# A stack of four graph layers on one core: logarithms over eight slots, a compare-and-multiply sort, sums on other engines, packed dense layers

## The chip, the core and the metric

The kernel runs on one core of a Trainium2 chip. The metric is the time of one execution on the device in microseconds (us), lower is better. The engines are TensorE (PE, matmuls; its weight loads are listed as PEld), VectorE (DVE), ScalarE (ACT), GpSimd (POOL) and SyncE (SP), which here only issues transfers.

## What is computed

`x` is 128 graphs of 128 nodes with 64 features, `adj` 128 matrices of 128x128, about a quarter of their entries nonzero and all of those below 0.16. Ahead of each of four layers stands a layer norm and a ReLU, and each layer's result is added to `x`:

```python
h = jnp.maximum(_layernorm(x), 0.0);  x = x + L0(h, adj)
# L0: Chebyshev, z0 = h, z1 = adj@h, z2 = 2*adj@z1 - z0, z3 = 2*adj@z2 - z1, sum of zk @ theta[k]
h = jnp.maximum(_layernorm(x), 0.0);  x = x + L1(h, adj)
# L1: relu(D^-1/2 (adj + I) D^-1/2 (h @ kernel)), D the row sums of adj + I
h = jnp.maximum(_layernorm(x), 0.0);  x = x + L2(h, adj)
# L2: cos = (h @ h.T) / (|h_n||h_m| + 1e-7);  softmax(beta*cos + mask(cos < 0) + 10*adj) @ h
h = jnp.maximum(_layernorm(x), 0.0);  x = x + L3(h, adj)
# L3: e_k = exp(-10*(adj_ij - 0.1*k)**2), 150 of them;  ssp(v) = softplus(v) - log 2
#     w_ij = ssp(ssp(e @ W1 + b1) @ W2 + b2);  out_i = h_i * sum_j w_ij
```

The last layer is the costly one: two dense layers of 64 features for each of the 128x128x128 entries of `adj`. Since w depends on `adj_ij` alone, the entries that are zero share one value. The kernel computes it once and runs the dense layers over the nonzero entries only.

## The kernel before

**Tiles and periods.** Four graphs (G = 4) make a tile, 32 tiles in all. The work on a tile runs through a period of nine units (UNITS), and every engine has its instructions written out in this frame, with a hardware loop over two periods in the middle (`periods`). A unit is 1024 columns of the last layer. Per unit, ACT runs `exp1` (L617), `rbf` (L613), `log1` (L622) and `exp2` (L627), PE runs `layer1` (L840), `arg` (L830) and `layer2` (L848), DVE the two halves of `tree` (L1322, L1326), and POOL one `product` (L536).

**Sort and slots.** DVE sorts every row of `adj`, 56 places deep, in seven rounds: MAX8 takes the eight largest (L1125), MATCH_REPLACE8 sets them to zero (L1132, preceded by a MATCH_VALUE_LOAD that the profile lists as an instruction of its own). The rows are then ordered by their number of nonzero entries: POOL writes the counts on a diagonal (`count_diag`, L503), PE forms differences (`delta`), DVE counts the positive ones (`ranks`, L1195) and makes permutation matrices (`perms`), PE permutes (`rank_parts`, L924). So the later slots are full in few rows only, and BLOCKS lists how many slots have how many rows.

**The last layer's sums.** softplus is written as log(1 + exp v). The second logarithm is taken over products: `tree` adds the constant `einv` to exp(v) and multiplies pairs of slots, `product` multiplies two such products, so a logarithm (`log2`, L637, three instructions per tile) covers four slots. DVE adds seven slot groups (`sum_slots`, L1333), POOL adds the rest (`close_sums`, L541 and L545), and PE transposes and permutes back (`sT_mm`, `sperm`).

**Packing.** `layer1` has 64 rows of weights per matmul, the first on partitions 0 to 63 and the second on 64 to 127. `layer2` uses the 128x128 matrix `w2bd`, with W2 on its diagonal twice and zeros beside it. An fp32 matmul shows as two passes, so a group of two shows as x4.

**The other layers' steps** are placed between units by four tables of slots, PE_AT, ACT_AT, DVE_AT and POOL_AT: slot 4u+i of unit u, i = 0 and 1 ahead of `layer2`, the second half of `exp1`/`rbf`, and so on. A step that waits for a semaphore holds up all that stands behind it on its engine. Each layer norm is DVE (sum, centre: L1208, L1210), POOL (square, L494), DVE (sum, scale and epsilon: L1215, L1217), POOL (power, L498), DVE (L1221). The Chebyshev products are L872 and L881, the row sums of `adj` L887, the norms' outer product L968 with its mask from DVE (`norm_rows`, L1275), the dot products L974, and POOL forms 10*adj for the logits (L509) and a copy of h beside a column of ones (L523).

SP loads `adj` and `x` two tiles ahead, stores the finished tile (`store_out`), and keeps x3 and h4 in a scratch tensor (`store_x3`); its queue is in order. An alternative path for inputs beyond the sort's depth or the bounds on the values (`general`) is guarded by a flag and does not run here.

## Time and profile before

| | |
|---|---|
| median of 3 runs (lowest, highest) | 1530.24 us (1530.18, 1530.9) |
| profiled execution | 1529.8 us |
| its span, first to last instruction | 1528.0 us |
| PE busy | 1428.0 us, 93% |
| DVE busy | 1393.0 us, 91% |
| ACT busy | 1325.9 us, 87% |
| POOL busy | 738.5 us, 48% |
| mean granted clock of TensorE | 0.996 of 2.4 GHz |

The span is what the profiler sees; the time of the execution holds a little more around it. Busy time is that in which an engine has at least one instruction in flight. On PE the ends of matmuls are modelled, so what a group costs is read from start to start. A line number names a line of the kernel before.

### The profile page before, as it was taken

What the parts mean: (1) busy time and instruction counts of PE and PEld (TensorE: products, weight loads), DVE (VectorE), ACT (ScalarE), POOL (GpSimd) and SP (SyncE); (2) the same over time, 40 slices, a digit from 0 to 9 for tenths busy, and PEclk for the clock granted to TensorE, in tenths of its full rate; (3) what the DMA queues carried; (4) which work ended last, traced back from release to release, by engine and by line L of the source; (5) the groups of instructions that cost most, each with busy time, mean ns of one, the idle gap of its engine ahead of it and who ended that gap; (6) DMA issues with size and microseconds to landing.
All of it is one profiled execution on the core that took longest, in us unless ns stands there. A gap on an engine that the chain in (4) does not pass through costs nothing.

```text
span 1528.0 us, 32587 instructions
## 1 busy us (share of the span) xinstructions
PE 1428.0 (93%) x9135; PEld 814.8 (53%) x9135; DVE 1393.0 (91%) x5655; ACT 1325.9 (87%) x1767; POOL 738.5 (48%) x1009
## 2 busy tenths in 40 slices
PE   3899999999999999999999999999999999999995
PEld 2555555555555555555555555555555555555542
DVE  7699999989999998999999999898999989999864
ACT  1499999989989899898989989899898989989995
POOL 1344555455455454555455455454555455445443
PEclk9999999999999999999999999999999999999998
DMA  1000000000000000000000000000000000000000
GB/s 48 11 18 22 5 22 18 22 22 21 11 14 17 21 21 21 10 14 18 21 21 21 11 14 17 21 21 21 7 17 18 21 21 21 11 15 17 11 12 15
DMA packets 61828, 27.30 MB, mean 18 GB/s; under 512 B 36880, under 2 KB 61456, under 8 KB 61712
## 3 DMA queue, kind: packets, MB, share of 16 engines
q1 hardware_dynamic: 61712, 26.20, 6.1%
q14 instruction: 97, 0.79, 0.2%
q8 instruction: 19, 0.31, 0.1%
HBM read 13.60 MB, written 12.58 MB: 17 GB/s over the span
## 4 chain that ended last, share of the span: by engine, by line
PE 51%; issue 17%; DVE 14%; ACT 12%; POOL 6%; DVEq 0%; ACTq 0%; POOLq 0%
PE ps_v L848 18%; PE ps_v L840 10%; PE ps_a L872 4%; PE ps_a L881 4%; ACT wbuf L627 4%; PE ps_arg L830 3%; DVE srt_w L1132 3%; ACT hbuf L622 3%; DVE srt L1125 3%; POOL prod L536 2%; POOL rstd L498 2%; ACT sbuf L617 2%; ACT lq L637 2%; DVE t L1322 1%; PE ps_b L974 1%
## 5 line engine op out<-in xcount | busy, mean ns | idle before, releaser
L848 PE MATMUL ps_v<-hbuf,w2bd 128*128 128x512 f32 x1152 | 553.1, 602 | 18.5 <-ACT wbuf L627 18.5
L536 POOL TENSOR_TENSOR prod<-t 128x256 f32<-128x256 f32 x288 | 215.1, 747 | 314.6 <-DVE t L1326 314.6
L617 ACT ACTIVATE sbuf<-ps_v,b1c 128x1024 f32<-128x1024 f32 x288 | 327.2, 1136 | 29.0 <-PE ps_v L840 28.9
L627 ACT ACTIVATE wbuf<-ps_v 128x1024 f32<-128x1024 f32 x288 | 302.5, 1050 | 37.7 <-PE ps_v L848 36.7
L840 PE MATMUL ps_v<-ebuf,w1z 64*128 64x512 f32 x1152 | 327.1, 644 | 6.1 <-ACT sbuf L617 4.4
L622 ACT ACTIVATE hbuf<-sbuf 128x1024 f32<-128x1024 f32 x288 | 313.9, 1090 | 0.8
L848 PEld LDWEIGHTS ps_v<-hbuf,w2bd 128*128 128x128 f32 x1152 | 196.4, 190 | 166.2 <-issue 164.6
L494 POOL TENSOR_TENSOR sq<-xc 128x256 f32<-128x256 f32 x128 | 86.6, 677 | 346.4 <-DVE xc L1210 346.4
L1326 DVE SCALAR_TENSOR_TENSOR t<-wbuf,einv,t 128x512 f32<-128x512 f32 x288 | 226.1, 785 | 0.2
L830 PEld LDWEIGHTS ps_arg<-ranked,c16s 128*128 128x128 f16 x1792 | 82.8, 98 | 216.8 <-issue 193.3
L613 ACT ACTIVATE ebuf<-ps_arg 128x512 f32<-128x512 f32 x288 | 180.2, 626 | 6.3 <-PE ps_arg L830 6.3
L840 PEld LDWEIGHTS ps_v<-ebuf,w1z 64*128 64x128 f32 x1152 | 87.6, 185 | 162.7 <-ACT ebuf L613 86.4
L1132 DVE MATCH_REPLACE8 srt_w<-srt,srt_w 128x128 f32<-128x128 f32 x640 | 168.8, 273 | 0.0
L1125 DVE MAX8 srt<-srt_w 128x8 f32<-128x128 f32 x768 | 166.5, 279 | 0.4
L1322 DVE TENSOR_SCALAR t<-wbuf,einv 128x512 f32<-128x512 f32 x288 | 140.1, 487 | 22.9 <-ACT wbuf L627 21.2
L498 POOL TENSOR_TENSOR rstd<-var,expo 128x4 f32<-128x4 f32 x128 | 140.3, 1103 | 18.3 <-DVE var L1217 18.2
L637 ACT ACTIVATE lq<-prod 128x768 f32<-128x768 f32 (+2 forms) x96 | 139.6, 1454 | 3.0 <-POOL prod L536 3.0
L830 PE MATMUL ps_arg<-ranked,c16s 128*128 128x128 f16 (+6 forms) x1792 | 126.6, 202 | 0.0
L872 PE MATMUL ps_a<-th,hT 128*128 128x128 f32 x512 | 106.3, 300 | 16.4 <-ACT b3x L651 15.1
L872 PEld LDWEIGHTS ps_a<-th,hT 128*128 128x128 f32 x512 | 81.4, 195 | 53.1 <-issue 26.8
L545 POOL TENSOR_TENSOR sT<-sT,lq 128x8 f32<-128x8 f32 (+5 forms) x224 | 87.1, 389 | 17.7 <-POOL sT L545 0.2
L1333 DVE TENSOR_REDUCE sT<-lq 128x256 f32<-128x1792 f32 x32 | 64.4, 2013 | 2.7 <-ACT lq L637 2.7
(179 smaller groups left out, 2393.5 us busy)
## 6 DMA issues: line engine op xcount, KB each, us to landing
adj_t<-in_adj SPq DMA_DIRECT2D x32, 256.0 KB, 2.9
x_t<-in_x SPq DMA_DIRECT2D x32, 128.0 KB, 2.8
x_h<-x SPq DMA_DIRECT2D x32, 128.0 KB, 1.7
x_h<-h SPq DMA_DIRECT2D x32, 128.0 KB, 1.7
out<-ofin SPq DMA_DIRECT2D x32, 128.0 KB, 2.0
c32s<-in_table SPq DMA_DIRECT2D x1, 387.0 KB, 5.0
c16s<-in_table SPq DMA_DIRECT2D x1, 384.0 KB, 4.5
thin<-in_L_gnn_theta SPq DMA_DIRECT2D x2, 64.0 KB, 2.4
```

Source lines behind the costliest of these rows:

```text
L536: pool.tensor_tensor(prods[:, :, 128 * u:128 * u + 128], n[:, :, 0, :], n[:, :, 1, :], ALU.mult).then_inc(prod_done, 1)
L613: act.activation(e_of(j), ps_arg[:, :], ACT.Exp).then_inc(e_done, 1)
L617: act.activation(sbuf1[q][:, :], ps_v1[:, :], ACT.Exp, bias=b1c[:, 0:1]).then_inc(s1_done, 1)
L622: act.activation(hbuf[q][:, :], sbuf1[q][:, :], ACT.Ln, bias=1.0).then_inc(h_done, 1)
L627: act.activation(wbuf[q][:, :], ps_v2[:, :], ACT.Exp).then_inc(w_done, 1)
L830: m = pe.matmul(ps_arg[:, 128 * i + c:128 * i + c + r], c16s[:, H_ARGW + 128 * j:H_ARGW + 128 * j + 128], ranked[p][:, n, 0:r], start=True ...
L840: m = pe.matmul(ps_v1[:, 512 * i:512 * i + 512], w1z[k, i, :], e_of(u)[k, :], start=True, stop=True)
L848: m = pe.matmul(ps_v2[:, r], w2bd[:, :], hbuf[q][:, r], start=True, stop=True)
L872: return pe.matmul(ps_a[:, 128 * h:128 * h + 128], hT[:, h, :], w, start=True, stop=stop)
L1125: m = dve.max(srt[:, g, 8 * r:8 * r + 8], (srt_w if r else adj_t[p])[:, g, :])
L1132: m = dve.match_replace(srt_w[:, g, :], srt[:, g, 8 * r:8 * r + 8], (srt_w if r else adj_t[p])[:, g, :], 0.0)
L1326: dve.scalar_tensor_tensor(out=b, in0=w[:, :, 0:2, :], scalar=einv[:, 0:1], in1=a, op0=ALU.add, op1=ALU.mult)\
```

## The change

- `layer2` becomes four matmuls of 64x64, one for each quarter of the array: k picks the partitions of weights and input, o those of the output. Halves of the result change places, which `sperm` undoes.
- POOL multiplies the products of odd units into those of even ones, and within unit 8 three small pieces, so that a logarithm covers eight slots; `log2` has two instructions, of 2x256 and 2x380 columns. `sum_slots` goes; `close_sums` on POOL adds all.
- The sort removes by comparison: a value stays if it is less than the eighth largest, a SCALAR_TENSOR_TENSOR of (v < s) * v.
- DVE's `ranks` writes zeros and ones for four graphs in one instruction and PE counts them with a column of ones (`rank_mm`); `perms` reads the ranks from PSUM.
- The row sums of `adj` come as a 65th column of the second Chebyshev product. `row_sums` goes.
- The epsilon of the layer norms moves from DVE to POOL; the factor 1/64 goes into constants elsewhere. The second layer norm's output step goes: PE transposes the centred values, ACT applies the ReLU as it copies, and the scale is multiplied into the degree factor on POOL (`degree_scale`). `norm_rows` moves from DVE to POOL.
- 10*adj goes: SP loads `adj` a second time (`load_again`) and the factors are 0.1 on beta and 10 in the exponential. h is written beside its column of ones directly; its transposes are four of 64 rows instead of two of 128, and the dot products use 64 rows.
- The checks for the flag: maxima and counts are kept in small tensors in place of three checks with an accumulator.
- All four slot tables are new; two lines of them stand below.

```diff
-QH = COLS // 4
-LQ_PARTS = 3
+QF = 512
+QE, QG, QEND = QF, QF + 120, QF + 124
+QH = QF + 128
+LQ_PARTS = 2
...
-DVE_AT = {"lnA1": 0, "counts": 0, "lnB1": 1, "ln_var_A1": 2, "max0": 3, "ln_var_B1": 3, "remove0": 4,
...
+DVE_AT = {"counts": 0, "lnA1": 2, "lnB1": 3, "ln_var_A1": 6, "ranks": 7, "split_parts": 8, "ln_var_B1": 9,
...
+            def load_again(T, k, p):
+
+                upto(sp, logit_done, T - 1)
+                sp.dma_start(adj_c[p][:, :, :], adj[tile_slice(T)].rearrange("g i j -> i g j")).then_inc(adjc_in[p], 16)
...
             def ln_power(ln, v, a, o):
+                pool.wait_ge(ln["var"], v)
+                pool.tensor_tensor(a[:, :], a[:, :], eps4[:, :], ALU.add).then_inc(ln["vareps"], 1)
                 pool.wait_ge(ln["vareps"], v)
                 pool.tensor_tensor(o[:, :], a[:, :], expo[:, :], ALU.pow).then_inc(ln["rstd"], 1)
...
-            def adj_times_10(T, k, p):
-                pool.wait_ge(adj_in[p], 32 * (k + 1))
-                upto(pool, logit_done, T - 1)
-                pool.tensor_tensor(adj10[p][:, :, :], adj_t[p][:, :, :], ten[:, :].unsqueeze(2).broadcast_to([128, G, N]), ALU.mult)\
-                    .then_inc(adj10_done, 1)
...
+            def norm_rows(T, k, p):
+                pool.wait_ge(nT_done, T + 1)
+                pool.tensor_tensor(nTm[:, :, :], nT[:, :].unsqueeze(1).broadcast_to([G, G, 128]),
+                                   c32s[0:G, C_NMASK:C_NMASK + 512].rearrange("b (g m) -> b g m", g=G), ALU.mult)\
+                    .then_inc(nTm_done, 1)
...
             def product(t, u, q, prods):
 
-                pool.wait_ge(t2_done, UNITS * t + u + 1)
+                v = UNITS * t + u + 1
+                pool.wait_ge(t2_done, v)
                 if u == 0:
                     upto(pool, lq_done, LQ_PARTS * (t - 1))
-                n = t2[q]
-                pool.tensor_tensor(prods[:, :, 128 * u:128 * u + 128], n[:, :, 0, :], n[:, :, 1, :], ALU.mult).then_inc(prod_done, 1)
+                a, b = t2[q][:, :, 0, :], t2[q][:, :, 1, :]
+                j = slice(128 * (u // 2), 128 * (u // 2) + 128)
+                if u % 2 == 0:
+                    pool.tensor_tensor(prods[:, :, j], a, b, ALU.mult).then_inc(prod_done, 1)
+                else:
+                    upto(pool, fold_done, 5 * t + u // 2)
+                    pool.tensor_tensor(odd[:, :, :], a, b, ALU.mult).then_inc(prod_done, 1)
+                    pool.wait_ge(prod_done, v)
+                    r = 128 if u < 7 else 112
+                    j = slice(128 * (u // 2), 128 * (u // 2) + r)
+                    pool.tensor_tensor(prods[:, :, j], prods[:, :, j], odd[:, :, 0:r], ALU.mult).then_inc(fold_done, 1)
+                if u == 8:
+                    pool.wait_ge(prod_done, v)
+                    for o, x, c, r in ((QE, odd, 112, 16), (QE + 80, prods, QE + 112, 8), (QG, prods, QG + 4, 4)):
+                        m = pool.tensor_tensor(prods[:, :, o:o + r], prods[:, :, o:o + r], x[:, :, c:c + r], ALU.mult)
...
             def close_sums(T, k, p):
 
-                pool.wait_ge(sred_done, T + 1)
+                pool.wait_ge(lq_done, LQ_PARTS * (T + 1))
+                pool.tensor_tensor(lq[p][:, :, 0:256], lq[p][:, :, 0:256], lq[p][:, :, 256:512], ALU.add).then_inc(stail_step, 1)
+                upto(pool, sT_pe, T)
...
             def log2(T, k, p, i):
 
-                a, b = ((0, 3), (3, 7), (7, 9))[i]
-                act.wait_ge(prod_done, 9 * T + b)
-                upto(act, sred_done, T - 1)
+                a, b, n = ((0, 256, 2), (256, QEND, 5))[i]
+                act.wait_ge(fold_done, 5 * T + n)
                 upto(act, stail_step, TAIL * (T - 1))
-                o = lq[p][:, :, 0:7 * 128].rearrange("k h (r j) -> k h j r", j=7)[:, :, a:b, :] if i < 2 else \
-                    lq[p][:, :, 7 * 128:QH].rearrange("k h (j r) -> k h j r", j=2)
-                act.activation(o, prod[p][:, :, 128 * a:128 * b].rearrange("k h (j r) -> k h j r", j=b - a), ACT.Ln).then_inc(lq_done, 1)
+                act.activation(lq[p][:, :, a:b], prod[p][:, :, a:b], ACT.Ln).then_inc(lq_done, 1)
...
                 upto(act, dots_pe, T)
-                for e in range(2):
-                    m = act.copy(h2T[64 * e:64 * e + 64, e::2, :],
-                                 ps_b[64 * e:64 * e + 64, 0:256].rearrange("f (h n) -> f h n", h=2))
-                m.then_inc(h2T_done, 1)
+                act.copy(h2T[:, :, :].rearrange("f g n -> f (g n)"), ps_b[0:F, :]).then_inc(h2T_done, 1)
...
             def layer2(t, u, q):
+                pe.wait_ge(consts_in, N_CONST)
                 pe.wait_ge(h_done, 9 * t + u + 1)
                 upto(pe, w_done, 9 * t + u)
                 for i in range(2):
-                    r = slice(512 * i, 512 * i + 512)
-                    m = pe.matmul(ps_v2[:, r], w2bd[:, :], hbuf[q][:, r], start=True, stop=True)
+                    o = slice(64 * i, 64 * i + 64)
+                    for e in range(2):
+                        k = slice(64 * e, 64 * e + 64)
+                        m = pe.matmul(ps_v2[o, 512 * e:512 * e + 512], w2bd[k, k], hbuf[q][k, 512 * i:512 * i + 512],
+                                      start=True, stop=True)
...
             def cheb(T, order, rhs, done, v, signal):
 
                 pe.wait_ge(done, v)
+                w = F + 1 if order == 2 else F
                 for h in range(2):
-                    m = feat(h, th[:, order, :], rhs is None)
+                    m = feat(h, thz[:, :] if order == 2 else th[:, order, :], rhs is None, 2 * w)
                     if rhs is not None:
                         for g in (2 * h, 2 * h + 1):
-                            m = pe.matmul(ps_a[:, F * g:F * g + F], adj_tr[:, g, :], rhs[:, g, :], start=False, stop=g % 2 == 1)
...
-            def row_sums(T, k, p):
-                pe.wait_ge(x1_done, T + 1)
-                for g in range(G):
-                    m = pe.matmul(ps_a[:, g:g + 1], adj_tr[:, g, :], onesc[:, :], start=True, stop=True)
-                m.then_inc(rs_done, 1)
 
...
+            def rank_mm(T, k, p):
+
+                pe.wait_ge(later_done, T + 1)
+                for g in range(G):
+                    m = pe.matmul(ps_rank[:, g:g + 1], later[:, g, :], ones16[:, :], start=True, stop=True)
+                m.then_inc(rank_done, 1)
 
...
             def sort_remove(T, k, p, r):
                 dve.wait_ge(sort_step, SORT_STEPS * T + 2 * r + 1)
-                dve.memset(gate[:, :], 0.0)
                 for g in range(G):
-                    m = dve.match_replace(srt_w[:, g, :], srt[:, g, 8 * r:8 * r + 8], (srt_w if r else adj_t[p])[:, g, :], 0.0)
+                    v = (srt_w if r else adj_t[p])[:, g, :]
+                    m = dve.scalar_tensor_tensor(out=srt_w[:, g, :], in0=v, scalar=srt[:, g, 8 * r + 7:8 * r + 8], in1=v,
+                                                 op0=ALU.is_lt, op1=ALU.mult)
                 m.then_inc(sort_step, 1)
...
             def ranks(T, k, p):
                 dve.wait_ge(delta_done, T + 1)
-                for g in range(G):
-                    m = dve.tensor_scalar(junk[:, g, :], ps_rank[:, 128 * g:128 * g + 128], 0.0, None, ALU.is_gt, ALU.add,
-                                          accum_out=rank[:, g:g + 1])
-                m.then_inc(rank_done, 1)
+                dve.tensor_scalar(later[:, :, :].rearrange("n g m -> n (g m)"), ps_rank[:, :], 0.0, None, ALU.is_gt)\
...
             def ln_var(ln, v, sqr, o):
                 dve.wait_ge(ln["sq"], v)
                 dve.tensor_reduce(o[:, :], sqr[:, :, :], AX.X, ALU.add).then_inc(ln["var"], 1)
-                dve.wait_ge(ln["var"], v)
-                dve.tensor_scalar(o[:, :], o[:, :], 1.0 / F, EPS_LN, ALU.mult, ALU.add).then_inc(ln["vareps"], 1)
...
-            def sum_slots(T, k, p):
-
-                dve.wait_ge(lq_done, LQ_PARTS * (T + 1))
-                upto(dve, sT_pe, T)
-                dve.tensor_reduce(sT[:, :, :], lq[p][:, :, 0:7 * 128].rearrange("k h (r j) -> k h r j", j=7),
-                                  AX.X, ALU.add).then_inc(sred_done, 1)
```

PE, unit 4 and 5 of a steady period, before: the row-sum matmuls stand behind `layer2` (L848).

```order
L968 MATMUL ps_b<-nTm,nT 128x512
L840 MATMUL ps_v<-ebuf,w1z 128x512 x2
L830 MATMUL ps_arg<-ranked,c16s 128x112 x4
L830 MATMUL ps_arg<-ranked,c16s 128x16 x4
L924 MATMUL ps_rank<-perm,parts 32x128 x16
L974 MATMUL ps_b<-h2T 128x128 x4
L848 MATMUL ps_v<-hbuf,w2bd 128x512 x2
L887 MATMUL ps_a<-onesc,adj_tr 128x1 x4
L840 MATMUL ps_v<-ebuf,w1z 128x512 x2
```

And of the changed kernel, the end of unit 4 and units 5 and 6 (L897 is `layer2`, L886 `layer1`, L876 `arg`, L977 `rank_parts`, L1028 the dot products, L1034 the transposes of the softmax):

```order
L1028 MATMUL ps_b<-h2T 128x128 x4
L897 MATMUL ps_v<-hbuf,w2bd 64x512 x4
L886 MATMUL ps_v<-ebuf,w1z 128x512 x2
L876 MATMUL ps_arg<-ranked,c16s 128x80 x4
L876 MATMUL ps_arg<-ranked,c16s 128x32 x4
L876 MATMUL ps_arg<-ranked,c16s 128x8 x4
L876 MATMUL ps_arg<-ranked,c16s 128x4 x8
L977 MATMUL ps_rank<-perm,parts 32x128 x16
L917 MATMUL ps_a<-c32s,xc 128x128 x2
L897 MATMUL ps_v<-hbuf,w2bd 64x512 x4
L886 MATMUL ps_v<-ebuf,w1z 128x512 x2
```

Each `layer2` is four matmuls instead of two, `layer1` follows it directly at four of nine places, and `rank_parts` of the second half has moved one unit back.

DVE, unit 4 of a steady period, before: two removals with the gate's MEMSET ahead.

```order
L1130 MEMSET gate 128x1
L1132 MATCH_REPLACE srt_w<-srt,srt_w 128x128 x4
L1322 TENSOR_SCALAR t_1<-wbuf,einv 128x512
L1237 TENSOR_TENSOR x<-ps_a,x_t 128x256
L1208 TENSOR_REDUCE ln_sum<-x 128x4
L1210 SCALAR_TENSOR_TENSOR xc<-ln_sum,x 128x256
L1123 MEMSET gate 128x1
L1125 MAX srt<-srt_w 128x8 x4
L1130 MEMSET gate 128x1
L1132 MATCH_REPLACE srt_w<-srt,srt_w 128x128 x4
```

And of the changed kernel, unit 4 (L1180 is MAX8, L1187 the removal, L1249 `perms`, L1357 and L1361 the tree):

```order
L1180 MAX srt<-srt_w 128x8 x4
L1249 TENSOR_SCALAR perm<-c16s,ps_rank 128x128 x4
L1187 SCALAR_TENSOR_TENSOR srt_w<-srt_w,srt 128x128 x4
L1178 MEMSET gate 128x1
L1180 MAX srt<-srt_w 128x8 x4
L1277 TENSOR_TENSOR d<-ps_a,b3x 128x256
L1357 TENSOR_SCALAR t_1<-wbuf,einv 128x512
L1187 SCALAR_TENSOR_TENSOR srt_w<-srt_w,srt 128x128 x4
L1361 SCALAR_TENSOR_TENSOR t_1<-wbuf,einv,t_1 128x512
```

The removal changes its kind of instruction, and a maximum and its removal no longer stand together as often.

## Rows read from the trace of the kernel before

**Rows 1.** The page, part 1: busy us (share of the span) and instructions.

```profile
PE 1428.0 (93%) x9135; PEld 814.8 (53%) x9135; DVE 1393.0 (91%) x5655; ACT 1325.9 (87%) x1767; POOL 738.5 (48%) x1009
```

**Rows 2.** Windows view: stretch, its us, busy us by engine, granted clock, DMA.

```profile
236.70:281.70 45.00, 43.85 (x287) 25.02 (x286) 43.09 (x177) 41.29 (x57) 22.85 (x32) 1.00 0.06 18
101.70:1472.50 1370.80, 1319.90 (x8551) 751.36 (x8550) 1284.74 (x5193) 1239.79 (x1651) 689.66 (x931) 1.00 0.06 18
```

**Rows 3.** Waits of DVE: line, for what, us in total, times, longest.

```profile
DVE nz L1143 <- issue: 32.9, 12, 3.0
```

**Rows 4.** Timeline of PE, 712 to 738 us: start, us, line, operation.

```profile
713.50 1.88 PE L848 MATMUL ps_v<-hbuf,w2bd 128*128 128x512 f32 x4
715.22 0.39 PE L872 MATMUL ps_a<-th,hT 128*128 128x128 f32 x2
...
728.18 1.13 PE L840 MATMUL ps_v<-ebuf,w1z 64*128 64x512 f32 x4
729.24 0.40 PE L830 MATMUL ps_arg<-ranked,c16s 128*128 128x128 f16 x4
...
734.65 1.95 PE L848 MATMUL ps_v<-hbuf,w2bd 128*128 128x512 f32 x4
736.54 1.13 PE L840 MATMUL ps_v<-ebuf,w1z 64*128 64x512 f32 x4
```

**Rows 5.** Timeline of PE in two narrow stretches, around 728.5 and 729.05 us.

```profile
728.18 0.70 PE L840 MATMUL ps_v<-ebuf,w1z 64*128 64x512 f32 x2
...
728.71 0.60 PE L840 MATMUL ps_v<-ebuf,w1z 64*128 64x512 f32 x2
```

**Rows 6.** Timeline of PE, `rank_parts`.

```profile
719.09 0.41 PE L924 MATMUL ps_rank<-perm,parts 128*32 128x128 f16 x16
```

**Rows 7.** By-form view, PE and ACT: count | busy us, mean ns | idle before.

```profile
L622 ACT ACTIVATE hbuf<-sbuf 128x1024 f32<-128x1024 f32 x288 | 313.9, 1090 | 0.8
...
L637 ACT ACTIVATE lq<-prod 128x1024 f32<-128x1024 f32 x32 | 68.5, 2139 | 0.8 <-POOL prod L536 0.8
...
L637 ACT ACTIVATE lq<-prod 128x768 f32<-128x768 f32 x32 | 51.2, 1598 | 0.0
...
L887 PE MATMUL ps_a<-onesc,adj_tr 128*128 128x1 f32 x256 | 31.3, 243 | 0.1
...
L637 ACT ACTIVATE lq<-prod 128x512 f32<-128x512 f32 x32 | 20.0, 624 | 2.1 <-POOL prod L536 2.1
```

**Rows 8.** By-form view, DVE.

```profile
L1333 DVE TENSOR_REDUCE sT<-lq 128x256 f32<-128x1792 f32 x32 | 64.4, 2013 | 2.7 <-ACT lq L637 2.7
...
L1217 DVE TENSOR_SCALAR var<-var 128x4 f32<-128x4 f32 x128 | 29.6, 231 | 4.4
...
L1221 DVE SCALAR_TENSOR_TENSOR hcur<-xc,rstd 128x256 f32<-128x256 f32 x64 | 26.8, 418 | 0.1
...
L1275 DVE TENSOR_TENSOR nTm<-nT,c32s 4x512 f32<-4x512 f32 x32 | 21.6, 676 | 0.6 <-ACT nT L679 0.6
```

**Rows 9.** Timeline of POOL and DVE, from 700.1 and from 715.9 us.

```profile
700.13 1.03 POOL L503 TENSOR_TENSOR diag<-c16s,cnt 128x512 f16<-128x512 f16 x1
700.17 1.54 DVE L1326 SCALAR_TENSOR_TENSOR t<-wbuf,einv,t 128x512 f32<-128x512 f32 x1
...
701.64 0.28 DVE L1125 MAX8 srt<-adj_t 128x8 f32<-128x128 f32 x1
...
715.97 0.73 POOL L536 TENSOR_TENSOR prod<-t 128x256 f32<-128x256 f32 x1 [3.05 <-DVE t L1326]
716.10 0.07 DVE L1132 MATCH_VALUE_LOAD srt_w<-srt,srt_w 128x8 f32 x1
...
716.36 0.07 DVE L1132 MATCH_VALUE_LOAD srt_w<-srt,srt_w 128x8 f32 x1
```

**Rows 10.** Source view of L1326 and L1132: durations, least/median/most ns; first and last start.

```profile
L1326 DVE SCALAR_TENSOR_TENSOR t<-wbuf,einv,t x288: 731/745/1547, 65.0 to 1512.8; 128x512 f32<-128x512 f32 x144
...
L1132 DVE MATCH_REPLACE8 srt_w<-srt,srt_w x640: 262/275/281, 7.6 to 1423.7; 128x128 f32<-128x128 f32 x160
```

310 lines of the change are left out of this document (169 added, 141 removed), and 5 rows, old and new, of the table DVE_AT.

## The prediction

> **What bounds the kernel now.** The page first: TensorE (PE) is busy for 93% of the span, VectorE (DVE) 91%, ScalarE (ACT) 87%, GpSimd (POOL) 48% [rows 1]. Three engines near 90% means that an average names no bound, so I read the span by stages in the windows view [rows 2]. The kernel walks 32 tiles in "periods" of nine units. From the first steady period (101.7 us) to the last (1472.5 us) lie 30 periods in 1370.8 us; one takes 45.0 us, and the 20.8 left over belong to the 12 turns of the hardware loop, 1.7 each, where VectorE's first operation of the body waits for 32.9 us of issue in 12 places [rows 3]. So the span is 101.7 + 30 x 45.0 + 12 x 1.7 + 55.5 = 1527.6 (1528.0 measured). The profiled execution took 1529.8 us, 1.8 more than its span and 0.4 under the median of 1530.24; I work on 1529.8.
>
> Inside a 45.0 us period PE is busy 43.85, DVE 43.1, ACT 41.3, POOL 22.9 [rows 2]. The reader should see that none of the first three is idle by 4 us: relieving one of them alone gives 0.7 us back, or nothing, before the next one binds. A change pays only by what it takes from all three, and POOL has room. The period over the busiest engine is 45.0/43.85 = 1.026, the price of the engines' waits on each other. PE's granted clock is 1.00 in the steady part (2.4 GHz); PE stays dense afterwards, so I leave it there.
>
> **PE: the second dense layer in four quarters.** L848 runs a 128x128 block-diagonal matrix, half of it zeros, as two fp32 matmuls of 512 columns in four passes. From such a group to the next instruction it takes 1.72 us (713.50 to 715.22), and 1.89 when a matmul of another array shape, L840, comes next [rows 4]. The new code issues four 64x64 matmuls, one per quarter of the array, in eight passes. Do the quarters run side by side? Halves by rows do: L840's two row halves, in fp32, start together (two passes at 728.18, two at 728.71) and are through in 1.06 us [rows 4, 5]. Quarters by columns do, in fp16: 16 matmuls of L924 take 0.41 us, 26 ns each for 128 columns [rows 6]. Both at once, in fp32, stands nowhere in the trace. Lower bound: 1.06, the price of L840. Upper bound: the column halves take turns, 1.06 plus two more passes of 0.43 (a quarter of 1.72), 1.92. I take 1.06, as both directions are shown, plus one more change of shape, 0.17 (1.89 less 1.72): 1.23. That is 0.49 to 0.66 less than now: nine times, **-5.2 us a period** (bounds -6.0, and +2.4 from 9 x (1.92 + 0.17 - 1.82)).
>
> The Trainium skill, page "TensorEngine Tiling (Array Packing)", section "Tiling Modes", says that changing the tiling mode drains the array. The trace agrees with 0.17 us [rows 4].
>
> Smaller PE items: the row-sum matmuls L887 go, 31.3 us in 32 tiles, -0.98 [rows 7]; the sums ride as column 65 of a Chebyshev product. Two more transposes for h2T, four one-column matmuls for the ranks, and two changes of shape around the 64-row dot products come in, each near the 0.17 to 0.2 of a few small passes, +0.7. Net -0.3. PE: 43.85 - 5.2 - 0.3 = **38.4**.
>
> **ACT: one logarithm per eight slots.** Three L637 instructions of 2139, 1598 and 624 ns, 4.4 us [rows 7]. The fold in fours becomes a fold in eights on POOL, so two instructions remain, of 512 and 760 elements: 0.62 from the form of that size, and 0.86 between that and L622's 1090 for 1024. That is -2.9. (The 1598 for 768 elements was written with a stride for the old reduction, which goes too; if reading in two pieces costs the same as that, 1.6 in place of 0.86.) The h2T copy becomes one instruction, -0.1. ACT: 41.3 - 3.0 = **38.3**, at most 39.0.
>
> **DVE.** L1333 goes, 2.01 us; L1217's 231 ns go four times to POOL, 0.92; ten more rows, the longest L1275's 676 ns and L1221's 418, make 2.48 (the masked norms, the second layer norm's output, a clamp, three checks, the degree product) [rows 8]. New small maxima take 0.3. A start comes 0.07 us before the previous end (700.17 + 1.54 against 701.64) [rows 9], so nine instructions less give 0.6 less than their durations: -4.5 us. Ranks in one instruction for four I cost at nothing. The sort's removal: 24 times a value load and MATCH_REPLACE8, 0.26 us from one to the next (716.10 to 716.36), become 24 SCALAR_TENSOR_TENSOR of 128 columns. The trace has no such size; 256 columns take 0.42 and 512 take 0.745 [rows 8, 10], a line that gives 0.25 at 128. I take 0.27, as MATCH_REPLACE8 itself: 0.20 from start to start, -1.4 (bounds: 0.25 and 0.42, -1.9 to +2.2). DVE: 43.1 - 5.9 = 37.2.
>
> Against it stands something that the diff does not show. MATCH_REPLACE8 is never slowed: 262, 275 and 281 ns are its least, median and most [rows 10], though POOL works beside it (L536 runs from 715.97 while the removal's loads go on at 716.10 and 716.36 as ever). L1326, a SCALAR_TENSOR_TENSOR with its tensors in SBUF, took 1.54 us where its median is 0.745: POOL's L503 had begun 0.04 us before it and ran 1.03 [rows 9, 10]. The new removal is of L1326's kind. A period has six removals of four instructions. POOL will be busy about 27 of 40 us (22.9, plus seven more products at 0.73 or less and a dozen small operations, less two copies), some of it in powers on four columns. I assume that every second removal meets a POOL instruction and waits half of its 0.8 (1.54 less 0.745): six times 0.2, **+1.2**. Bounds: nothing, and six full waits, +4.8. DVE: 37.2 + 1.2 = **38.4**.
>
> The Trainium skill, page "SBUF — State Buffer", section "SBUF: two separate sides", calls this an exclusive lock between a VectorE instruction with two SBUF inputs and a GpSimd instruction, held for the whole instruction. Rows 9 agree, and it speaks against this exchange: by it DVE keeps almost nothing of the sort's 1.4 us.
>
> The work given to POOL is hidden: 27 of 40. The second load of the adjacency (in place of POOL's times-ten copy) waits on SP's queue for the previous tile's logits, ahead of that tile's output store and of x3's; nothing on an engine needs these within half a period, so I cost it at nothing. If that cover went, each later store would be late by the load's wait.
>
> **The sum.** Busy after: PE 38.4, DVE 38.4, ACT 38.3. Times 1.026 is 39.4. ACT had 3.7 us of room in a period and now has no more than the others, so I add 0.6: **40.0 us a period**. The loop's turn keeps its 1.7. The part ahead loses one period's gain, 5.0; the part behind loses L1333 and about half a period's gain, 4.5. Span: 96.7 + 30 x 40.0 + 12 x 1.7 + 51.0 = 1368.1; plus 1.8: **1370 us**, 10% under the median before.
>
> **Rivals.**
> 1. Column halves in fp32 take turns. Then PE binds: 43.85 + 2.4 - 0.3 = 46.0, times 1.026 = 47.2 a period; 104 + 30 x 47.2 + 20.4 + 58 + 1.8 = 1600 us, slower than before. It decides from a layer-2 group of about 1.85 us. Against it: rows 5 and 6. Chance 6%.
> 2. ACT becomes the bound. The waits on PE and POOL that cost nothing today (45.0 - 41.3 = 3.7 us a period) stay: 38.3 + 3.7 = 42.0, 60 us more: 1430. For it: ACT empties PSUM for both layers, and that work is unchanged. Against: the slots of all engines are set anew. Chance 15%. The Trainium skill, page "TensorEngine Tiling (Array Packing)", section "Performance Considerations", has the rule behind it: packing does not speed up the emptying of PSUM.
> 3. All goes well: a layer-2 group of 1.15 and no lock, busiest engine 38.0, period 38.6: 1328 us. Chance 20%.
> 4. The lock costs its upper bound: DVE 42.0, times 1.026 = 43.1 a period: 1463 us. Chance 6%.
> 5. The three reliefs come out of step and nothing is won: 1530. All three engines lose 3 us or more, so 1%.
>
> The forecast itself, 1345 to 1405, has 52%. The range from 1325 to 1440 holds it, nearly all of 2 and most of 3; outside are 1, 4, 5 and the ends, near 20%. Under 0.2% (3 us) a measurement of this kernel cannot tell from no change. Faster by more than that 0.93, the same 0.01, slower 0.06.
>
> **What would show it.** In PE's timeline, the new layer-2 group: within 1.1 to 1.3 us, its passes starting in fours (right), or in pairs over 1.9 (rival 1). In the by-form view, the new SCALAR_TENSOR_TENSOR on srt_w: least near 0.27 us and a mean well above it, the long ones beside POOL; a mean equal to the least takes the lock away. L637's successors: 0.62 and 0.86. In the windows view, a steady period near 40.0 with PE, DVE and ACT each within 1 us of 38.4; ACT at 39 with PE under 37 is rival 2. The forecast is wrong above all if the period stands at another ratio to its busiest engine than 1.04, which rests on the old ratio and on a guess of 0.6.

## The result: slower by 1.4%, and the profile after

| | before | after |
|---|---|---|
| median | 1530.21 us | 1551.35 us (1549.07 to 1554.3, 4 runs) |
| ratio | 1 | 1.0138 [1.0125, 1.0151] |
| span of the profiled execution | 1528.0 | 1549.1 |
| DVE busy in the span | 1393.0 | 1396.2 |
| PE, ACT, POOL busy | 1428.0, 1325.9, 738.5 | 1342.5, 1231.0, 972.1 |
| mean granted clock of PE | 0.996 | 0.918 |

The forecast was 1370 us. The page of the kernel after: busy time, the clock in 40 slices, and the chain that ended last.

```profile
PE 1342.5 (87%) x10223; PEld 719.9 (46%) x10223; DVE 1396.2 (90%) x4066; ACT 1231.0 (79%) x1703; POOL 972.1 (63%) x1365
...
PEclk9999989999999898889989999899889988899996
...
DVE 44%; issue 23%; PE 16%; POOL 11%; ACT 4%; DVEq 1%; POOLq 0%; ACTq 0%
```

Against [rows 1], ACT lost 95 us of busy time, as meant, and PE only 86, half of what was meant, as its clock is lower. VectorE lost nothing: 1396 us for 1393, though it issues 4066 instructions in place of 5655. So the first question is what fills VectorE. The by-form view (count | busy us, mean ns | idle before) gives it, here of the kernel after.

```profile
L1187 DVE SCALAR_TENSOR_TENSOR srt_w<-srt_w,srt 128x128 f32<-128x128 f32 x640 | 223.4, 409 | 0.4
L1361 DVE SCALAR_TENSOR_TENSOR t<-wbuf,einv,t 128x512 f32<-128x512 f32 x288 | 216.8, 753 | 0.3
L1357 DVE TENSOR_SCALAR t<-wbuf,einv 128x512 f32<-128x512 f32 x288 | 171.9, 597 | 43.0 <-ACT wbuf L678 42.8
L1180 DVE MAX8 srt<-srt_w 128x8 f32<-128x128 f32 x768 | 166.0, 276 | 1.7
L1249 DVE TENSOR_SCALAR perm<-c16s,ps_rank 128x128 f16<-128x128 f16 x128 | 52.7, 472 | 0.4 <-PE ps_rank L967 0.4
...
L1187 DVE SCALAR_TENSOR_TENSOR srt_w<-adj_t,srt 128x128 f32<-128x128 f32 x128 | 46.8, 422 | 0.1
...
L1325 DVE SCALAR_TENSOR_TENSOR logit<-cosm,betat,adj_c 128x512 f32<-128x512 f32 x32 | 35.7, 1115 | 2.5
```

And three of these instructions in the kernel before:

```profile
L1322 DVE TENSOR_SCALAR t<-wbuf,einv 128x512 f32<-128x512 f32 x288 | 140.1, 487 | 22.9 <-ACT wbuf L627 21.2
...
L1290 DVE SCALAR_TENSOR_TENSOR logit<-cosm,betac,adj 128x512 f32<-128x512 f32 x32 | 27.1, 847 | 0.1
L1203 DVE TENSOR_SCALAR perm<-c16s,rank 128x128 f16<-128x128 f16 x128 | 24.4, 255 | 0.0
```

The removals (L1187) take 409 and 422 ns on the mean, for a forecast of 270. Instructions that kept their kind and size are longer too: the tree's add (L1357) 597 ns for 487, the permutation compares (L1249) 472 for 255, the logits (L1325) 1115 for 847. (The compares now read their rank from PSUM, and the logits the second load of `adj`.) MAX8, which reads one tile, takes 276 ns as before. The timeline at 253 us shows why (start, us, engine, line).

```profile
252.92 0.89 DVE L1249 TENSOR_SCALAR perm<-c16s,ps_rank 128x128 f16<-128x128 f16 x2
253.02 0.73 POOL L578 TENSOR_TENSOR prod<-prod,odd 128x256 f32<-128x256 f32 x1
...
253.72 1.27 POOL L550 TENSOR_TENSOR nTm<-nT,c32s 4x512 f32<-4x512 f32 x1
...
253.73 2.67 DVE L1187 SCALAR_TENSOR_TENSOR srt_w<-srt_w,srt 128x128 f32<-128x128 f32 x4
...
254.95 0.76 POOL L571 TENSOR_TENSOR prod<-t 128x256 f32<-128x256 f32 x1
```

Four removals take 2.67 us here; elsewhere four take 1.13. While GpSimd's mask (L550) and then its product (L571) run, the removals stand still. In the single records 19 removals beside this pair and the fold (L578) took 1.4 us each; the shortest removal of all took 0.33, the median one 0.34. Over 0.343 us each, all 768 removals lost 54 us, 1.7 a period. Two compares beside the fold take 0.89 us in place of some 0.4.

The other engines, by form: four quarters of the second layer, and the two logarithms.

```profile
L897 PE MATMUL ps_v<-hbuf,w2bd 64*64 64x512 f32 x2304 | 336.8, 655 | 33.9 <-ACT wbuf L678 33.9
```

```profile
L685 ACT ACTIVATE lq<-prod 128x760 f32<-128x760 f32 x32 | 26.6, 831 | 5.4 <-POOL prod L582 5.4
L685 ACT ACTIVATE lq<-prod 128x512 f32<-128x512 f32 x32 | 20.2, 630 | 43.9 <-POOL prod L578 43.9
```

2304 quarter passes keep PE busy for 336.8 us, 1.17 per unit, where L848 took 553.1, 1.92 per unit. At full clock, here in the run `a_mr` below, the eight passes of a unit start in fours, 0.48 us apart:

```profile
155.99 0.66 PE L897 MATMUL ps_v<-hbuf,w2bd 64*64 64x512 f32 x4
156.47 0.61 PE L897 MATMUL ps_v<-hbuf,w2bd 64*64 64x512 f32 x4
```

So the quarters do run side by side. From such a group to the next instruction it takes 1.02 us in most cases, for 1.72 to 1.89 before, whether the next has the shape 64x128 or 128x128. The logarithms take 0.63 and 0.83 us.

The second thing that is new is the clock. Periods of the kernel after, one row each (from the tree's L1361 of one period to that of the next): stretch, length, then busy time of PE, PEld, DVE, ACT and POOL, granted clock of PE.

```profile
519.20:566.89 47.69, 43.09 (x315) 22.97 (x315) 43.76 (x127) 37.29 (x52) 30.00 (x43) 0.86 0.07 20
...
711.49:755.44 43.95, 38.97 (x315) 21.05 (x315) 43.05 (x128) 37.28 (x52) 30.95 (x44) 0.96 0.07 20
...
893.74:938.79 45.05, 40.19 (x315) 21.89 (x315) 42.62 (x127) 37.49 (x52) 30.20 (x43) 0.92 0.07 21
```

None of these three holds a turn of the loop, and all have the same instructions (315 of PE). They take 43.95 us at a mean clock of 0.96 and 47.69 at 0.86. Before, every such row has 1.00. In windows of 1.5 us around a fall:

```profile
242.70:244.20 1.50, 0.95 (x14) 0.54 (x16) 1.50 (x4) 1.50 (x4) 1.42 (x3) 1.00 0.25 68
244.20:245.70 1.50, 0.94 (x8) 0.06 (x4) 1.50 (x6) 1.50 (x4) 1.50 (x2) 1.00 0.00 0
...
256.20:257.70 1.50, 0.61 (x18) 0.25 (x17) 1.46 (x8) 1.21 (x3) 0.00 (x0) 1.00 0.00 0
...
259.20:260.70 1.50, 1.50 (x8) 1.38 (x8) 1.06 (x3) 0.42 (x1) 0.73 (x2) 0.50 0.00 0
...
265.20:266.70 1.50, 1.50 (x40) 1.04 (x38) 1.50 (x5) 1.08 (x2) 1.34 (x3) 1.00 0.00 0
```

PE has gaps from 242 us on (0.95, 0.94, 0.61 of 1.50). From 258 us on it is granted 0.50, the 1.2 GHz level, for some 7 us, and VectorE and ScalarE are partly idle meanwhile (busy 1.06 and 0.42 of 1.50).

### The profile page after: what moved, and what is told of

The parts are those of the page before. It is cut to its first block, busy times and chain, and to the rows that moved or that the text cites. A ratio compares the mean times of both kernels' runs of the same rounds, so it can differ in the third digit from the quotient of the medians.

```text
span 1549.1 us, 33601 instructions
## 1 busy us (share of the span) xinstructions
PE 1342.5 (87%) x10223; PEld 719.9 (46%) x10223; DVE 1396.2 (90%) x4066; ACT 1231.0 (79%) x1703; POOL 972.1 (63%) x1365
## 4 chain that ended last, share of the span: by engine, by line
DVE 44%; issue 23%; PE 16%; POOL 11%; ACT 4%; DVEq 1%; POOLq 0%; ACTq 0%
DVE srt_w L1187 11%; DVE srt L1180 6%; DVE t L1361 6%; DVE t L1357 5%; PE ps_v L886 4%; PE ps_v L897 3%; DVE perm L1249 3%; POOL prod L571 3%; PE ps_b L1028 3%; PE ps_a L933 2%; PE ps_a L923 2%; POOL dinv L538 2%; DVE ln_sum L1254 2%; POOL odd L574 2%; POOL prod L578 2%
## 5 line engine op out<-in xcount | busy, mean ns | idle before, releaser
L897 PE MATMUL ps_v<-hbuf,w2bd 64*64 64x512 f32 x2304 | 336.8, 655 | 33.9 <-ACT wbuf L678 33.9
L886 PE MATMUL ps_v<-ebuf,w1z 64*128 64x512 f32 x1152 | 355.9, 696 | 0.0
L1187 DVE SCALAR_TENSOR_TENSOR srt_w<-srt_w,srt 128x128 f32<-128x128 f32 x640 | 223.4, 409 | 0.4
L1361 DVE SCALAR_TENSOR_TENSOR t<-wbuf,einv,t 128x512 f32<-128x512 f32 x288 | 216.8, 753 | 0.3
L1357 DVE TENSOR_SCALAR t<-wbuf,einv 128x512 f32<-128x512 f32 x288 | 171.9, 597 | 43.0 <-ACT wbuf L678 42.8
L876 PEld LDWEIGHTS ps_arg<-ranked,c16s 128*128 128x128 f16 x1792 | 86.1, 101 | 239.5 <-issue 209.7
L574 POOL TENSOR_TENSOR odd<-t 128x256 f32<-128x256 f32 x128 | 95.4, 745 | 143.8 <-DVE t L1361 143.8
L1180 DVE MAX8 srt<-srt_w 128x8 f32<-128x128 f32 x768 | 166.0, 276 | 1.7
L514 POOL TENSOR_TENSOR sq<-xc 128x256 f32<-128x256 f32 x128 | 119.0, 930 | 74.9 <-DVE xc L1256 74.9
L886 PEld LDWEIGHTS ps_v<-ebuf,w1z 64*128 64x128 f32 x1152 | 95.1, 200 | 117.5 <-issue 87.3
L876 PE MATMUL ps_arg<-ranked,c16s 128*128 128x128 f16 (+6 forms) x1792 | 131.1, 206 | 0.7 <-ACT ebuf L664 0.7
L571 POOL TENSOR_TENSOR prod<-t 128x256 f32<-128x256 f32 x160 | 127.3, 796 | 5.6 <-DVE t L1361 5.6
L538 POOL TENSOR_TENSOR dinv<-rsp,expo 128x4 f32<-128x4 f32 x32 | 32.5, 1017 | 116.6 <-DVE rsm L1290 116.6
L578 POOL TENSOR_TENSOR prod<-prod,odd 128x256 f32<-128x256 f32 (+1 forms) x128 | 96.7, 755 | 10.0
L897 PEld LDWEIGHTS ps_v<-hbuf,w2bd 64*64 64x64 f32 x2304 | 63.9, 136 | 70.0 <-issue 56.8
L525 POOL TENSOR_TENSOR diag<-c16s,cnts 128x512 f16<-128x512 f16 x32 | 37.3, 1167 | 80.7 <-DVE cnts L1204 80.7
```

The costliest lines, as they stand in the source:

```text
L571: pool.tensor_tensor(prods[:, :, j], a, b, ALU.mult).then_inc(prod_done, 1)
L876: m = pe.matmul(ps_arg[:, 128 * i + c:128 * i + c + r], c16s[:, H_ARGW + 128 * j:H_ARGW + 128 * j + 128], ranked[p][:, n, 0:r], start=True ...
L886: m = pe.matmul(ps_v1[:, 512 * i:512 * i + 512], w1z[k, i, :], e_of(u)[k, :], start=True, stop=True)
L897: m = pe.matmul(ps_v2[o, 512 * e:512 * e + 512], w2bd[k, k], hbuf[q][k, 512 * i:512 * i + 512], start=True, stop=True)
L1180: m = dve.max(srt[:, g, 8 * r:8 * r + 8], (srt_w if r else adj_t[p])[:, g, :])
L1187: m = dve.scalar_tensor_tensor(out=srt_w[:, g, :], in0=v, scalar=srt[:, g, 8 * r + 7:8 * r + 8], in1=v, op0=ALU.is_lt, op1=ALU.mult)
```

## The experiments

Theory A: VectorE and GpSimd exclude each other in SBUF. Theory B: the lower granted clock of PE costs the time. Theory C: the new order of slots does.

**One edit each: the removal, GpSimd's width, the second layer.**

`a_mr`: the removal as before, everything else as after.

```diff
 def sort_remove(T, k, p, r):
-    m = dve.scalar_tensor_tensor(out=srt_w[:, g, :], in0=v, scalar=srt[:, g, 8 * r + 7:8 * r + 8], in1=v,
-                                 op0=ALU.is_lt, op1=ALU.mult)
+    dve.memset(gate[:, :], 0.0)      # once ahead of the four
+    m = dve.match_replace(srt_w[:, g, :], srt[:, g, 8 * r:8 * r + 8], (srt_w if r else adj_t[p])[:, g, :], 0.0)
```

> The kernel after, with its 24 removals of a sort written again as MATCH_REPLACE8 (with their gate MEMSET) and nothing else changed. Theory A (exclusive access): a multiply of VectorE that reads two tiles in SBUF waits until a running GpSimd operation on SBUF has ended. In the kernel after the 128x128 removals that overlap a product or norm operation of GpSimd take 0.5 to 1.4 us in place of 0.34, in sum about 56 us over the run (1.8 us per period), so the time falls by 40 to 60 us, to 1490 to 1510 us, below the kernel before. Theory B (TensorE's clock): VectorE's extra time is hidden behind TensorE at its lower granted clock, and the time moves by less than 10 us, 1540 to 1555. Theory C (slots): VectorE and GpSimd wait for each other in the new order whatever a removal costs; the time falls by less than 25 us.

Measured: 1500.74 us, ratio to before 0.9802 [0.9786, 0.9819]; 51 us less than after, and faster than before. Its removals in the by-form view:

```profile
L1187 DVE MATCH_REPLACE8 srt_w<-srt,srt_w 128x128 f32<-128x128 f32 x640 | 168.9, 273 | 0.0
```

and one of its periods at full clock in the windows view:

```profile
190.78:233.63 42.85, 38.39 (x323) 20.46 (x319) 42.31 (x157) 38.37 (x54) 29.41 (x43) 1.00 0.09 24
```

The time lies in theory A's range. The row also gives PE and ACT at full clock: 38.39 and 38.37 us a period; VectorE alone, at 42.31, is far from 38.

`a_light`: GpSimd's fold 4 columns wide in place of 128, and the first sum 4 in place of 256.

```diff
-pool.tensor_tensor(prods[:, :, j], prods[:, :, j], odd[:, :, 0:r], ALU.mult)
+pool.tensor_tensor(prods[:, :, j][:, :, 0:4], prods[:, :, j][:, :, 0:4], odd[:, :, 0:4], ALU.mult)
```

> The kernel after with less work on GpSimd: the fold of an odd unit's product multiplies 4 columns in place of 128, and the first sum of the logarithms adds 4 columns in place of 256 (so the products and sums of slots are incomplete: this part is left out). GpSimd's busy time falls by some 3.4 us a period, of 30; VectorE's and TensorE's instructions are the same. Theory A (exclusive access): the tree's 128x512 add, the permutation compares and some removals lose their wait beside these folds: VectorE's busy time falls by 1 to 1.7 us a period and the time by 25 to 50 us, to 1500 to 1525. Theory B (TensorE's clock): no change beyond 10 us. Theory C (slots): a small gain, under 15 us, from shorter chains through GpSimd.

Measured: 1510.9 us, 40 less than after; VectorE busy 1348.0 for 1396.2 with the same instructions. Again in theory A's range: 48 us of VectorE's busy time came from GpSimd's folds and one sum.

`a_l2u`: the second layer as two block-diagonal matmuls, as before.

> The kernel after with the second dense layer as before: two 128x512 matmuls against the block weights in place of four 64x512 quarters. TensorE's busy time rises by about 5 us a period. Theory B (TensorE's clock): the packed layer leaves TensorE with gaps, and its granted clock fell from 0.996 to 0.918 for that reason; unpacked it is back at 0.98 or more, and the time stays within 10 us of the kernel after or falls below it (1520 to 1550). Theory A (VectorE and GpSimd hold each other up): TensorE isn't what ends last, the clock may return, and the time stays at 1540 to 1560. If TensorE were still the bound at its full rate the time would be 60 us or more above.

Measured: 1625.49 us, 74 more than after, clock 0.94. Both expectations of an unchanged time fell; the third, PE as the bound at once, came in. PE was busy 1512 of 1620.5 us. So packing is worth 74 us in this kernel, and it alone is not what lowers the clock, which rose from 0.918 to 0.94 and did not return. The run tells nothing for or against theory A.

`b_stt`: the kernel before, with only the new removal.

> The kernel before with one part of the change: the 24 removals as compare-and-multiply with two reads of one SBUF tile. The prediction's term: 1.4 us less a period, 1490 us. Theory A (exclusive access): start to start a removal takes 0.26 us either way (0.262 read in the kernel after), and those that meet a GpSimd product wait for it, so the time rises, by 10 to 45 us, to 1540 to 1575. Theories B and C: no change beyond 10 us.

Measured: 1569.15 us, ratio 1.025 [1.0233, 1.0267], 39 us more, in theory A's range. The edit that the prediction had priced at -1.4 us a period costs +1.2 in the old kernel.

**The wait by itself.** `micro` leaves the whole computation out. It runs nine operations of VectorE 32 times each alone, then beside ten 128x256 multiplies of GpSimd, in one execution.

> Leaves the whole computation out (the output is zeros): nine operations of VectorE 32 times each, alone and then beside ten 128x256 multiplies of GpSimd, the compare-and-multiply also beside GpSimd's 128x4 power. Theory A (exclusive access): alone, start to start, the 128x128 compare-and-multiply with two reads of one SBUF tile takes 0.26 us and MATCH_REPLACE8 with its value load 0.26 us; beside the multiplies the removal, the 128x256 multiply-add of two SBUF tiles, the 128x512 float32 add and the 128x128 float16 compare each wait for a GpSimd multiply at times (singles of 0.8 to 1.2 us), while MATCH_REPLACE8, MAX8, the row reduction and the add that reads PSUM stay within 5%. Beside the power nothing changes. Theory A' (only operations with two reads in SBUF): the float32 add and the float16 compare, of one read each, don't wait either.

By form, costliest first: of each pair the line with the lower number is alone (L53, L61, L69, L73, L81), the other beside the multiplies, and L59 is beside the power of 128x4.

```profile
L71 DVE TENSOR_SCALAR o<-a,sv 128x512 f32<-128x512 f32 x32 | 17.5, 623 | 0.0
...
L56 DVE SCALAR_TENSOR_TENSOR o<-a,sv 128x128 f32<-128x128 f32 x32 | 13.2, 488 | 0.0
L69 DVE TENSOR_SCALAR o<-a,sv 128x512 f32<-128x512 f32 x32 | 12.8, 481 | 0.0
...
L83 DVE TENSOR_TENSOR o<-ps,b 128x256 f32<-128x256 f32 x32 | 10.7, 411 | 0.0
L81 DVE TENSOR_TENSOR o<-ps,b 128x256 f32<-128x256 f32 x32 | 10.7, 411 | 0.0
...
L75 DVE TENSOR_SCALAR o<-i,sv 128x128 f16<-128x128 f16 x32 | 10.5, 405 | 0.0
L59 DVE SCALAR_TENSOR_TENSOR o<-a,sv 128x128 f32<-128x128 f32 x32 | 8.5, 340 | 0.0
L53 DVE SCALAR_TENSOR_TENSOR o<-a,sv 128x128 f32<-128x128 f32 x32 | 8.5, 343 | 0.0
L63 DVE MATCH_REPLACE8 o<-sin,a 128x128 f32<-128x128 f32 x32 | 8.4, 276 | 0.0
L61 DVE MATCH_REPLACE8 o<-sin,a 128x128 f32<-128x128 f32 x32 | 8.4, 276 | 0.0
...
L73 DVE TENSOR_SCALAR o<-i,sv 128x128 f16<-128x128 f16 x32 | 5.3, 249 | 0.0
```

The removal goes from 8.5 to 13.2 us, the float32 add (L69, L71) from 12.8 to 17.5, the float16 compare (L73, L75) from 5.3 to 10.5: each time 4.7 to 5.2 us for ten GpSimd instructions, so one wait of about 0.5 us for each. An operation that reads two different tiles (128x256) goes from 10.8 to 16.1, the compare with its scalar in PSUM from 5.4 to 10.6. MATCH_REPLACE8, MAX8, the row reduction and the add that reads PSUM (L81, L83) wait for nothing, and the removal does not wait for the 128x4 power (L59), though that takes 1.0 us in seven of eight cases. Theory A' falls: the add and the compare read one tile only. And the price without company: 32 removals last 8.5 us, MATCH_REPLACE8 with its load 8.4. The new form has no gain of its own but the gate's MEMSET.

The Trainium skill, page "SBUF — State Buffer", section "SBUF: two separate sides", lists both kinds as takers of one lock: a VectorE operation in a two-port mode, or with two SBUF inputs. The prediction used only the second kind. The run agrees that operations with two SBUF inputs wait, and that some with one do; in which mode the float32 add and the float16 compare run, no trace shows. The page also says that the lock is held for the full instruction; the power of 1.0 us that holds up nobody does not bear that out.

**GpSimd's products and sums narrowed, in three kernels.** The products, folds and sums of slots are 4 columns wide, every instruction is still issued. GpSimd's squares, its diagonal of counts and the mask of the norms stay as wide as they are.

```diff
-    pool.tensor_tensor(prods[:, :, j], a, b, ALU.mult).then_inc(prod_done, 1)
+    pool.tensor_tensor(prods[:, :, j][:, :, 0:4], a[:, :, 0:4], b[:, :, 0:4], ALU.mult).then_inc(prod_done, 1)
```

`a_mr_np`, on the kernel with MATCH_REPLACE8:

> The kernel after with MATCH_REPLACE8, and GpSimd's products, folds and sums of slots all narrowed to 4 columns (so the products and sums are left out; everything else is computed, and every instruction is still issued). Theory A says that each wide GpSimd operation costs VectorE up to one wait of 0.5 us: in the kernel with MATCH_REPLACE8 such waits sum to about 30 us on the permutation compares, 28 us on the tree's add and 12 us on a layer norm's centring. Without them VectorE's busy time falls from 1358 to 1280 to 1300 us and the time from 1501 to 1420 to 1450. If VectorE isn't the bound (TensorE's clock or the chain through the stages is), the time falls by less than 25 us.

`a_np`, on the kernel after itself:

> The kernel after as it is, with its compare-and-multiply removals, and GpSimd's products, folds and sums of slots narrowed to 4 columns (left out, as in the run that had MATCH_REPLACE8). Theory A: the compare-and-multiply is no slower than MATCH_REPLACE8 when nothing wide runs on GpSimd (0.26 us each, start to start), so the time is within 15 us of that run's 1408, and the 51 us between the two forms in the whole kernel are waiting alone. What is left of waits is that beside the 128x256 square of h (0.18 us twice a period) and the 4x512 mask of the norms. If the form itself is dearer, the time is 1430 or more.

`b_np`, on the kernel before:

> The kernel before with GpSimd's products and sums of slots narrowed to 4 columns (left out). Its MATCH_REPLACE8 removals don't wait for GpSimd, and the waits that the trace shows beside wide GpSimd operations sum to about 20 us of what these products cause. Theory A, that waiting beside wide GpSimd operations came in with the change: the time falls by 10 to 30 us only, to 1500 to 1520, where the same edit took 159 us off the kernel after. If GpSimd's wide operations cost the kernel before as much, 1400 or less, the change only kept a cost that was there.

| | products and sums wide | narrowed | VectorE busy |
|---|---|---|---|
| before | 1530.35 | 1527.12 | 1393.0 to 1383.6 |
| after | 1551.35 | 1391.77 | 1396.2 to 1270.9 |
| after, MATCH_REPLACE8 | 1500.74 | 1408.16 | 1357.8 to 1234.3 |

A period of `a_np`:

```profile
143.83:184.15 40.32, 38.03 (x323) 20.47 (x321) 39.64 (x127) 38.11 (x54) 20.54 (x43) 1.00 0.10 27
```

and one of `a_mr_np`:

```profile
144.15:184.18 40.03, 38.02 (x323) 20.47 (x321) 38.37 (x157) 38.10 (x54) 19.82 (x43) 1.00 0.10 27
```

The edit takes 160 us off the kernel after and 3 us off the kernel before. VectorE's own busy time falls by 125 us, with the same instructions: the tree's add by 34 us, the compares by 29, the removals by 16, and the rest in the layer norm's output, the logits and the sum of x. The clock comes back with it, 0.988 for 0.918. The edit also shortens GpSimd's own steps (busy 972.1 to 662.9 us), which are 11% of the chain of the kernel after and 4% of that of `a_np`; how the other 35 us divide between the clock and these steps, no run shows.

Both runs came in under their expected times (1420 to 1450, and within 15 us of 1408). For the first I had counted three rows, 70 us. Not counted were the logits (1728 ns on the mean in `a_mr`, 765 in `a_mr_np`), the layer norm's output (916 and 423) and the sum of x (772 and 431), 57 us together.

With the products narrowed the compare-and-multiply is 16 us faster than MATCH_REPLACE8 in the whole kernel, though VectorE is busy 1.3 us a period more. In `a_mr_np` VectorE waits 47.8 us for the Chebyshev product of TensorE, in `a_np` 9.0, and the granted clock is 0.967 there and 0.988 here; what brings the one run into this state and not the other stays open. What the kernel before ended on was PE (51% of its chain), and with the products narrowed it still is:

```profile
PE 63%; DVE 13%; ACT 12%; issue 11%; DVEq 0%; ACTq 0%; POOL 0%; POOLq 0%
```

(the chain of `b_np`). So the 9 us of VectorE's busy time that went there bought only 3.

**The clock.** `b_l2p` is the kernel before with the packed second layer alone. `a_fill` and `a_mr_fill` give PE 13 matmuls a period whose results no one reads, in the gaps:

```diff
+def fill(T, n):
+    upto(pe, att_done, T)
+    for i in range(n):
+        pe.matmul(ps_b[:, :], c16s[:, H_P128:H_P128 + 128], c16s[:, 0:512], start=True, stop=True)
...
+at("rank_mm", fill, c[0], 4)      # ahead of rank_mm; 3 ahead of hT_, 2 ahead of arg in units 5 to 7
```

> The kernel before with one part of the change: the second dense layer as four 64x512 quarters, its order of slots as before. The prediction's term is 5.2 us less of TensorE's time a period. VectorE is busy 43.1 us of a period of 45.0, so at most 1.9 us a period can go, and the time lies between 1475 and 1530. Theory B (TensorE's clock): with TensorE busy 39 of 44 us its granted clock falls below 0.97 in places and gives part of that back, 1500 to 1535. Without such a fall the clock stays at 0.99 and the time is 1475 to 1500.

> The kernel after with work added to TensorE that no one uses: 13 matmuls of 128x512 float16 a period (4 ahead of the wait of the rank sums, 3 ahead of the transposes of h, 2 in each of the units 5 to 7 ahead of the arguments), about 2.8 us a period at full clock. Theory B (TensorE's clock, granted lower after idle time): within the kernel after, periods with a granted clock of 0.96 take 43.9 us and those with 0.86 take 47.8 us; with the gaps filled the clock is back above 0.98 and the time falls by 30 to 90 us, to 1460 to 1520, though the work has grown. If the clock costs nothing (theory A alone), the time stays at 1551 or rises by up to 60 us.

> Both together: the removals as MATCH_REPLACE8 and the same 13 unused matmuls a period. If theories A and B each carry their own part of the loss, the time is below either alone: 1430 to 1475. If the clock costs nothing, it is 1500 to 1540.

`b_l2p`: 1516.97 us, ratio 0.9927 [0.9906, 0.9947], clock 0.978, in the range with a fall of the clock. Packing takes PE from 93 to 84%, from 43.85 to 38.4 us a period, and buys 0.7%. Even at full clock VectorE is busy 42.8 us of a period of 43.9, so the clock is not the main reason.
`a_fill`: 1531.12 us, 20 less than after, with more work; clock 0.959. `a_mr_fill`: 1488.81 us, ratio 0.9735 [0.9719, 0.9751], 12 less than `a_mr`; clock 0.992. I had expected 30 to 90 and at least 26. The direction is theory B's, the size is less. A period of `a_fill` at full clock and one at a mean of 0.93, with the same instructions:

```profile
797.62:842.05 44.43, 39.85 (x326) 21.01 (x324) 43.59 (x127) 37.24 (x52) 30.85 (x43) 1.00 0.08 21
...
983.57:1029.93 46.36, 42.95 (x326) 22.97 (x324) 43.55 (x127) 37.36 (x52) 30.21 (x43) 0.93 0.07 19
```

and one of `a_mr_fill`:

```profile
815.77:861.87 46.10, 43.24 (x346) 22.33 (x342) 42.21 (x157) 39.59 (x56) 29.63 (x44) 1.00 0.10 28
861.87:905.27 43.40, 39.33 (x322) 20.83 (x322) 42.23 (x158) 37.49 (x52) 29.70 (x44) 1.00 0.07 20
```

At a clock of 1.00 the second of these is 43.40 us for 42.23 of VectorE: a ratio of 1.028, with VectorE as the bound. The first holds a turn of the loop and takes 2.7 us more for the same work of VectorE.

**Looking for a faster version.** `a_best` is `a_mr_fill` with the four compares as one that reads its ranks from PSUM; `a_best2` moves four slots in it; `a_mix_fill` and `a_mix_pt_fill` use MATCH_REPLACE8 only in the two rounds of removals that had waited.

```diff
-for g in range(G):
-    m = dve.tensor_scalar(perm[:, g, :], c16s[:, H_IOTA:H_IOTA + 128], ps_rank[:, g:g + 1], None, ALU.is_equal)
+m = dve.tensor_tensor(perm[:, :, :], c16s[:, H_IOTA:H_IOTA + 128].unsqueeze(1).broadcast_to([128, G, 128]),
+                      bc(ps_rank[:, 0:G], 128), ALU.is_equal)
```

> The kernel after with MATCH_REPLACE8, the 13 unused matmuls, and the four permutation compares of float16 (each with one read in SBUF at the fast rate) written as one compare of two tensors, one of them read from PSUM. An add of that form, SBUF and PSUM, kept its 0.41 us beside GpSimd's multiplies. Theory A: the compare takes 0.6 to 0.7 us where the four took 0.65 us and two waits of 0.5 us; 25 to 30 us of waits go, and the time falls from 1489 to 1455 to 1475. If the waits only move to the next operation, the time stays within 10 us of 1489.

> The fastest kernel so far (MATCH_REPLACE8, 13 unused matmuls, one compare for the permutations; 1485 us) with four slots moved: the difference of the Chebyshev sum on VectorE from slot 17 to 18 and TensorE's last product from 17 to 18, the row sums that follow from 19 to 21 and GpSimd's square from 18 to 21. In that kernel VectorE waits 41 us in all for TensorE's third product in slot 17. If those waits are the reason that the 33 us taken off VectorE bought only 4 us, the time falls to 1450 to 1475; if they only appear elsewhere, it stays within 10 us of 1485.

> The kernel after with the 13 unused matmuls and MATCH_REPLACE8 in the first two of six rounds of removals, where the compare-and-multiply waited (0.42 and 0.64 us on the mean; 0.34 to 0.37 in the other four rounds, which keep it). Theory A: at least as fast as MATCH_REPLACE8 in all six, 1475 to 1490. If the compare-and-multiply itself is dearer, 1490 to 1510.

> The same with the permutations as one compare of two tensors. Theory A: 25 us of waits less than without it; since VectorE then waits for TensorE in slot 17, the most of it is lost again: 1465 to 1485. If every wait taken away moved the end, 1450.

`a_best`: 1484.88 us, ratio 0.9705 [0.9689, 0.9722], the fastest complete kernel here, and the second of its two expectations. The compare takes 664 ns and never waits, and VectorE is busy 33 us less, but only 4 us come of it. Its waits:

```profile
DVE d L1287 <- PE ps_a L942: 41.2, 31, 4.0
DVE nz L1210 <- issue: 29.3, 12, 2.7
```

In `a_mr_fill` the first is 6.9 us in all: VectorE now arrives early at the Chebyshev difference and stands there. The second, at the loop's turns, is 33.5 there, on two lines. `a_best2` tried to mend that and took 1622.21 us, 137 more; neither expectation held. VectorE's busy time is even lower there (1306.0); it is the others that wait:

```profile
POOL dinv L538 <- DVE rsm L1300: 188.6, 32, 21.6
ACT sbuf L668 <- PE ps_v L888: 187.3, 75, 5.9
...
PEld ps_a L954 <- DVE ysc L1305: 108.2, 32, 3.6
```

In `a_best` these three are 96.1, 21.6 and 41.4 us. Which of the four moves does it was not tried. Theory C has this much: the order can cost 137 us, nearly as much as the products, but the order of the kernel after, filled and with MATCH_REPLACE8, runs outside the loop's turns at 1.028 of its busiest engine, its waits for GpSimd counted as busy.

`a_mix_fill`: 1511.23 us, above theory A's 1475 to 1490 and 22 above `a_mr_fill`; it lies 1 us above the range for a dearer compare-and-multiply, which `micro` does not show. VectorE is busy 4.6 us more than in `a_mr_fill`, and at the turn of the loop it waits longer, 47.6 us for 33.5:

```profile
DVE nz L1215 <- issue: 47.6, 13, 4.1
```

`a_mix_pt_fill`: 1488.12 us, 3 us above its 1465 to 1485, and no better than MATCH_REPLACE8 in all six rounds (`a_best`). Why the turn is dearer in `a_mix_fill` stays open.

## Why the prediction was wrong, step by step

- **PE 38.4 a period: the number is right at full clock, its terms in part.** `a_mr` has 38.39. The quarters run side by side, so rival 1 is out. But a group takes 1.02 us to the next instruction and not 1.23: the 0.17 for a change of shape is not there, though the shape changes from 64x64 to 64x128. And `b_l2p`, with packing alone, already has 38.40, so the smaller items, forecast at -0.3, came to nothing. Against the kernel without it, packing is worth 74 us.
- **ACT 38.3: right.** 38.37; the logarithms took 0.63 and 0.83 for 0.62 and 0.86. ACT is not the bound (79% busy), so rival 2 is out.
- **VectorE's own work, 37.2: nearly right.** `a_mr_np` has 38.37 with the old removal. The prediction's sum with the old removal is 37.2 + 1.4 = 38.6.
- **The removal, -1.4: wrong, it is near 0.** The single instruction lasts 0.34 us, not 0.27, and 0.263 us lie from start to start for 0.260. The line through 256 and 512 columns ran too low at 128. What goes is the gate's MEMSETs, 0.35 us a period in the kernel before.
- **The lock, +1.2: this step failed.** GpSimd's products and sums cost VectorE 125.3 us, 3.9 a period, and the removals still wait 1.2 a period beside the norm mask and the square of h (37 us over 32 tiles, from the single records of `a_np`): 5.1 in all, above even the upper bound of 4.8. For the removals alone the term was not far off: they lose 1.7 a period in the kernel after. What was missing is every other instruction of VectorE, about twice as much: the tree's add, the compares, a layer norm's output and the logits meet the same GpSimd operations. The row that it rested on, [rows 9], shows the wait on the tree (L1326), which stays in the kernel after, and the prediction carried it over to the removals only. Rival 4 named the mechanism, with its price of 1463 too small and 6% too unlikely.
- **"The work given to POOL is hidden: 27 of 40": wrong.** It is busy about 30 us a period and makes up 11% of the chain that ended last, for 6% before. Above all its idle time was no cover, since what its work costs is VectorE's time. The second load of the adjacency did cost nothing: no engine's waits name it.
- **"PE stays dense": wrong.** The granted clock fell to 0.918 on the mean. Filling the gaps gave 20 us back in the kernel after and 12 with MATCH_REPLACE8, at the cost of the filling itself; what the clock costs in full no run shows.
- **40.0 us a period: close without the products' waits, and in part by luck.** With GpSimd's products narrowed the kernel after has 38.03, 39.64 and 38.11 us of PE, DVE and ACT in 40.32. That is a ratio of 1.017 to a VectorE 1.2 us busier than forecast, and the two errors cancel; in `a_mr_np` it is 1.043 (40.03 for 38.37). `a_np` takes 1391.77 us, 22 above the forecast. Most of that lies between 103.53 and 1302.53 us, in 29 periods and twelve turns of the loop:

```profile
103.53:1302.53 1199.00, 1111.56 (x9257) 595.57 (x9255) 1143.86 (x3655) 1108.33 (x1538) 597.62 (x1219) 0.99 0.09 26
```

  By the forecast these take 29 x 40.0 + 12 x 1.7 = 1180.4 us, 18.6 less than the 1199.0 here: some 0.35 us a period, and turns of 2.4 us in place of 1.7.
- **Rival 5** has the nearest time, 1530, but not by its mechanism: the three reliefs are there (1391.77 us) once the products' waits are gone.

So the 181 us between 1551 and 1370 are 160 us that came with GpSimd's products and sums, 125 of them VectorE's busy time, and some 20 of the rest. The range, 1325 to 1440, took the lock's upper bound for 1463 and left it outside.

## What to carry to other kernels

Work that is moved to an engine with room is not free when its instructions hold up those of the bound: each added GpSimd operation on wide SBUF tiles can cost VectorE one wait of 0.5 us, and the count must be made over every VectorE instruction of the waiting kind, old and new. Before an instruction is exchanged, look at whether the old one was immune (here MATCH_REPLACE8, MAX8, the row reduction and the add with one of its two tensors in PSUM) and price the new one with the longest duration in its row, not the median. And relieving PE while another engine stays full opens gaps, and here the granted clock fell after them: 0.978 with packing alone, 0.918 in the kernel after.

## What the runs showed that I had not expected

- Ten GpSimd multiplies cost each waiting kind of VectorE operation the same 4.7 to 5.3 us, whether it reads one tile (float32 add, float16 compare), one tile twice (the removal) or two.
- A GpSimd power on 128x4 that takes 1.0 us does not hold up the removal; a mask on 4x512 that takes 1.4 us does: in `a_np` 26 removals beside it alone lost 1.0 us each.
- Periods with the same instructions took 43.95 us at a clock of 0.96 and 47.69 at 0.86 in one execution.
- Four slots moved by one to three places cost 137 us.
